# Expert results added into four rows a token by accumulating indirect writes, in place of eight written rows

## The edit

The buffer's rows are used as 4 a token: the even and the odd pairs of experts have 2,048 rows each, and in each the first and the second expert of a pair (the side) have one row a token. The indirect writes now add to what the buffer (zeroed as before) holds. Slots without a token get rows of their own in the unused upper half, and are now written (added) too. Two chunks of the same parity and side may meet in one row, so each indirect write from the sixth on waits until the one five before it has landed. Two parts of 2 MB are read back and summed in place of four.

```diff
         if step == 1:
             V.wait_ge(*meta.at(5 * b + 1))
-            V.tensor_tensor(v[:, 0], o, m.xe7[:, at, :, W8:BASE].rearrange("p e r j -> p (e r) j"),
+            V.tensor_tensor(v, o, m.xe7[:, at, :, W8:BASE].rearrange("p e r j -> p (e r) j"),
                             ALU.mult).then_inc(meta.sem, 1)
-            V.tensor_tensor(v[:, 1], o, m.rank7[:].unsqueeze(1).to_broadcast([P, 3 * n, 8]),
-                            ALU.mult).then_inc(meta.sem, 1)
+            V.tensor_tensor(m.to7[b % 2][:, 0:3 * n], m.at7.rearrange("p b e r -> p (b e r)")[:, q],
+                            m.xe7[:, at, :, BASE].rearrange("p e r -> p (e r)"), ALU.add).then_inc(meta.sem, 1)
...
-            V.tensor_tensor(m.di7[:, q], m.wd7[:, 1, q], m.xe7[:, at, :, BASE].rearrange("p e r -> p (e r)"),
-                            ALU.add).then_inc(meta.sem, 1)
+            V.tensor_tensor(m.di7[:, q], m.to7[b % 2][:, 0:3 * n], m.none7[:, 0:3 * n], ALU.min).then_inc(
+                meta.sem, 1)
...
+            if q >= 5:
+                G.wait_ge(*ysc[(q - 5) % NY].at(16 * ((q - 5) // NY + 1)))
             G.indirect_dma_start(
                 out=m.buf_out, out_offset=bass.IndirectOffsetOnAxis(ap=m.di7[:, q:q + 1], axis=0),
                 in_=m.ye7[q % NY][:], in_offset=None, bounds_check=NONE - 1,
-                oob_is_err=False).then_inc(ysc[q % NY].sem, 16)
+                oob_is_err=True, compute_op=ALU.add).then_inc(ysc[q % NY].sem, 16)
...
-        for n in (3, 2, 1, 0):
-            if n == 3:
+        for n in (1, 0):
+            if n:
                 S.wait_ge(*xt.at(ns))
                 S.wait_ge(*meta.at(5 * batches))
-            if n == 2:
+            else:
                 S.wait_ge(*up.at(ns))
-            if n == 1:
-                S.wait_ge(*down.at(ns))
             landed(chunks - 1 - 3 * n)
...
-        for n in (3, 2, 1):
-            tensor_sum(n)
+        tensor_sum(1)
...
-            if k >= 2:
-                vector_sum(nl + 1 - k)
-        V.wait_ge(*red.at(5))
+            if k == nl:
+                vector_sum(1)
+        V.wait_ge(*red.at(1))
```

More of the change, by code:

```diff
@@ L276, in memory @@
     m.my7i, m.my7 = [a(n, [P, (LAST - FIRST) // 2, 3], dt) for n, dt in (("my7i", I32), ("my7", F32))]
-    m.rank7i, m.rank7 = [a(n, [P, 8], dt) for n, dt in (("rank7i", I32), ("rank7", F32))]
+    m.none7i, m.none7 = [a(n, [P, 6], dt) for n, dt in (("none7i", I32), ("none7", F32))]
+    m.at7i, m.at7 = [a(n, [P, (LAST - FIRST + 3) // 4, 2, 3], dt) for n, dt in (("at7i", I32), ("at7", F32))]
     m.line7, m.chunk7, m.pair7 = [a(n, [P, 2, 8]) for n in ("line7", "chunk7", "pair7")]
@@ L301, in memory @@
     m.ye7 = [a(f"ye7{i}", [P, D]) for i in range(NY)]
-    m.wd7 = a("wd7", [P, 2, 3 * (LAST - FIRST) // 2])
+    m.wd7 = a("wd7", [P, 3 * (LAST - FIRST) // 2])
     m.own7 = [a(f"own7{i}", [P, 6, 8]) for i in range(2)]
-    m.pick7 = [a(f"pick7{i}", [P, 2, 6, 8]) for i in range(2)]
+    m.pick7 = [a(f"pick7{i}", [P, 6, 8]) for i in range(2)]
+    m.to7 = [a(f"to7{i}", [P, 6]) for i in range(2)]
     m.di7 = a("di7", [P, 3 * (LAST - FIRST) // 2], U32)
     assert a.at <= top + 5120
-    a = Room(nc, rest)
-    m.rw7 = [a(f"rw7{i}", [P, NT, 2, D]) for i in range(2)]
-    assert a.at <= rest + 7 * 5120
     a = Room(nc, rest + NW * 5120 + 12 * 2048)
-    m.rw7.append(Room(nc, a.at + NX * 3 * ROW * 4)("rw72", [P, NT, 2, D]))
-    m.rw7.append(a("rw73", [P, NT, 2, D]))
+    m.rw7 = [Room(nc, a.at + NX * 3 * ROW * 4)("rw70", [P, NT, 2, D]), a("rw71", [P, NT, 2, D])]
 def compact_memory(nc, m, at, end):
@@ L3192, in __init__ @@
         self.rw = sig("row_weights", 48)
-        self.places = sig("places", 5)
+        self.places = sig("places", 9)
     def sync(self):
@@ L3212, in gpsimd_places @@
                channel_multiplier=1).then_inc(c.sem, 1)
-        G.iota(m.rank7i[:], pattern=[[2 * P * NT, 4], [1, 2]], base=0, channel_multiplier=0).then_inc(c.sem, 1)
-        G.wait_ge(*c.at(3))
-        G.tensor_copy(m.my7[:], m.my7i[:]).then_inc(c.sem, 1)
-        G.tensor_copy(m.rank7[:], m.rank7i[:]).then_inc(c.sem, 1)
+        G.iota(m.none7i[:], pattern=[[P, 6]], base=NONE // 2, channel_multiplier=1).then_inc(c.sem, 1)
+        G.iota(m.at7i[:], pattern=[[0, (LAST - FIRST + 3) // 4], [2 * P * NT, 2], [0, 3]], base=0,
+               channel_multiplier=0).then_inc(c.sem, 1)
+        G.wait_ge(*c.at(4))
+        G.tensor_copy(m.none7[:], m.none7i[:]).then_inc(c.sem, 1)
+        G.tensor_copy(m.my7[:], m.my7i[:]).then_inc(c.sem, 1)
+        G.tensor_copy(m.at7[:], m.at7i[:]).then_inc(c.sem, 1)
+        for n, b in enumerate((m.at7[:, :, :, 2], m.at7[CAP - P:P, :, :, 1])):
+            G.wait_ge(*c.at(7 + n))
+            G.tensor_scalar(b, b, 1.0, 1.0, ALU.add, ALU.mult).then_inc(c.sem, 1)
+        G.wait_ge(*c.at(9))
     def vector_stats(self, g, x):
@@ L3338, in gpsimd_scatter @@
             if g == 0:
-                G.wait_ge(*self.places.at(5))
+                G.wait_ge(*self.places.at(9))
                 G.wait_ge(*m.zeroed.at(16 * 8))
@@ L3626, in few @@
     ysc = [sig(f"placed{y}", 16 * -(-chunks // NY)) for y in range(NY)]
-    rld, rld_last = [sig(f"load{n}", 16) for n in range(4)], sig("load4", 16)
-    red, x, out = sig("rows_sum", 6), sig("x", 4 * nl + 3), sig("st_out", 16 * 3)
+    rld, rld_last = [sig(f"load{n}", 16) for n in range(2)], sig("load4", 16)
+    red, x, out = sig("rows_sum", 2), sig("x", 4 * nl + 3), sig("st_out", 16 * 3)
     summed, xs = sig("rows_sum_psum", 1), sig("x_by_scalar", 2)
@@ L3771, in tensor_sum @@
         T.wait_ge(*(rld[n] if n else rld_last).at(16))
-        if n == 3:
+        if n:
             T.wait_ge(*ye.at(chunks))
         for j in range(2):
-            first, last = n == 3 and j == 0, n == 0 and j == 1
+            first, last = n == 1 and j == 0, n == 0 and j == 1
             T.matmul(B[6][:], m.ident[:], m.rw7[n][:, 0:2, j, :], start=first, stop=last)
@@ L3798, in scalar_out @@
                 A.wait_ge(*ysc[q % NY].at(16 * (q // NY)))
-            A.activation(m.ye7[q % NY][:], out_bank(q), ACT.Copy, scale=m.wd7[:, 0, q:q + 1]).then_inc(ye.sem, 1)
+            A.activation(m.ye7[q % NY][:], out_bank(q), ACT.Copy, scale=m.wd7[:, q:q + 1]).then_inc(ye.sem, 1)
     def scalar_hidden(s):
@@ L3847, in vector_meta @@
         o = m.own7[b % 2][:, 0:3 * n, :]
-        v = m.pick7[b % 2][:, :, 0:3 * n, :]
+        v = m.pick7[b % 2][:, 0:3 * n, :]
         if step == 0:
@@ L3855, in vector_meta @@
             V.wait_ge(*meta.at(5 * b + 1))
-            V.tensor_tensor(v[:, 0], o, m.xe7[:, at, :, W8:BASE].rearrange("p e r j -> p (e r) j"),
+            V.tensor_tensor(v, o, m.xe7[:, at, :, W8:BASE].rearrange("p e r j -> p (e r) j"),
                             ALU.mult).then_inc(meta.sem, 1)
-            V.tensor_tensor(v[:, 1], o, m.rank7[:].unsqueeze(1).to_broadcast([P, 3 * n, 8]),
-                            ALU.mult).then_inc(meta.sem, 1)
+            V.tensor_tensor(m.to7[b % 2][:, 0:3 * n], m.at7.rearrange("p b e r -> p (b e r)")[:, q],
+                            m.xe7[:, at, :, BASE].rearrange("p e r -> p (e r)"), ALU.add).then_inc(meta.sem, 1)
         if step == 2:
             V.wait_ge(*meta.at(5 * b + 3))
-            V.reduce_sum(m.wd7[:, :, q], v, AX.X).then_inc(meta.sem, 1)
+            V.reduce_sum(m.wd7[:, q], v, AX.X).then_inc(meta.sem, 1)
         if step == 3:
             V.wait_ge(*meta.at(5 * b + 4))
-            V.tensor_tensor(m.di7[:, q], m.wd7[:, 1, q], m.xe7[:, at, :, BASE].rearrange("p e r -> p (e r)"),
-                            ALU.add).then_inc(meta.sem, 1)
+            V.tensor_tensor(m.di7[:, q], m.to7[b % 2][:, 0:3 * n], m.none7[:, 0:3 * n], ALU.min).then_inc(
+                meta.sem, 1)
     def vector_gated(s):
@@ L3874, in vector_sum @@
     def vector_sum(n):
-        r, had = m.rw7[n], m.rw7[3]
+        r = m.rw7[n]
         V.wait_ge(*rld[n].at(16))
@@ L3879, in vector_sum @@
                         ALU.add).then_inc(red.sem, 1)
[L3880 to L3883, removed]
     def vector():
@@ L3904, in vector @@
                 dense.vector_add(q, LAST + q // 2, q % 2, ns + 2 * q, x, lambda t: 4 * (q - 2) + t % 4 + 1 if q >= 2 else 0)
-            if k >= 2:
-                vector_sum(nl + 1 - k)
-        V.wait_ge(*red.at(5))
+            if k == nl:
+                vector_sum(1)
+        V.wait_ge(*red.at(1))
         V.wait_ge(*dense_done(7))
-        V.tensor_tensor(m.X[:, by_vector, :], m.X[:, by_vector, :], m.rw7[3][:, by_vector, 0, :],
+        V.tensor_tensor(m.X[:, by_vector, :], m.X[:, by_vector, :], m.rw7[1][:, by_vector, 0, :],
                         ALU.add).then_inc(x.sem, 1)
         vector_sum(0)
-        V.wait_ge(*red.at(6))
+        V.wait_ge(*red.at(2))
         V.wait_ge(*x.at(4 * nl + 1))
```

## What the kernel has to compute

```python
    def _L3_ffn_ref(hidden_states, gate_w, gate_proj_w, up_proj_w, down_proj_w):
        ...
        x = hidden_states.reshape(-1, h)
        router_logits = x @ gate_w
        routing_weights, selected = jax.lax.top_k(router_logits, K)
        routing_weights = jax.nn.softmax(routing_weights, axis=-1)
        ...
        down = jax.lax.ragged_dot(jax.nn.silu(gate) * up, down_proj_w, group_sizes)
        unsort = jnp.argsort(order)
        out = down[unsort].reshape(-1, K, h)
        out = jnp.sum(out * routing_weights[..., None], axis=1)
        return out.reshape(b, s, h)
    ...
    x = x + _L3_ffn_ref(_layernorm(x, axis=-1), L3_ffn_gate_w, L3_ffn_gate_proj_w, L3_ffn_up_proj_w, L3_ffn_down_proj_w)
```

## Baseline

| what | value |
|---|---|
| time, median of 3 | 658.26 us |
| profiled execution: its time / its span | 658.3 us / 655.6 us |
| TensorE matmul busy | 600.9 us (92%) |
| VectorE, ScalarE, GpSimd busy | 519.9, 427.5, 364.3 us |
| L3932, the indirect writes to `rows_out` | 87, 91.5 us busy on GpSimd |
| queue 1 (plain transfers) | 82.33 MB, 37.5% of 16 DMA engines' span |
| queue 0 (the indirect writes of L3932 and of L3343) | 17.18 MB, 7.1% of 16 DMA engines' span |

### Its profile

How to read it: one execution, slowest core, us unless ns; L and a number is a source line. 1 busy time by engine, 2 the same in 40 slices (tenths; PEclk the granted TensorE clock), 3 DMA queues, 4 the chain that set the end, 5 groups by cost and what they waited for, 6 DMA issues and landing times.

```text
span 655.6 us, 14285 instructions
## 1 busy us (share of the span) xinstructions
PE 600.9 (92%) x4996; PEld 504.7 (77%) x5000; DVE 519.9 (79%) x1534; ACT 427.5 (65%) x1150; POOL 364.3 (56%) x524
## 2 busy tenths in 40 slices
PE   3998989998899978988999999999889999999987
PEld 2987877776578953467888788777669999999963
DVE  6395489999966777968677988976988999999576
ACT  3635568948945348866776666655336999999720
POOL 6615857985610032742454388777751666777730
PEclk9998998999989999999999999989799999999999
DMA  8999312300010014006900012254545999998296
GB/s 305 340 279 272 135 36 89 130 1 2 1 51 1 2 54 188 1 1 207 362 33 1 10 70 69 73 194 140 168 143 213 305 310 317 325 316 288 89 355 251
DMA packets 47700, 100.49 MB, mean 153 GB/s; under 512 B 7390, under 2 KB 27951, under 8 KB 46246
## 3 DMA queue, kind: packets, MB, share of 16 engines
q1 hardware_dynamic: 40374, 82.33, 37.5%
q0 software_dynamic: 7248, 17.18, 7.1%
HBM read 60.04 MB, written 43.12 MB: 157 GB/s over the span
## 4 chain that ended last, share of the span: by engine, by line
PE 56%; DVE 22%; POOL 11%; issue 5%; ACT 4%; DMA 1%; POOLq 0%; DVEq 0%; ACTq 0%
PE bank L349 12%; PE bank L351 11%; PE bank L350 11%; PE bank L2650 4%; PE bank L3693 3%; POOL slots_in L3343 3%; PE bank L2668 2%; DVE st L382 2%; POOL hl L1238 2%; DVE sc6n L2762 2%; DVE HN L402 1%; PE bank L2658 1%; DVE pt L1451 1%; DVE nm L1459 1%; PE bank L3776 1%
## 5 line engine op out<-in xcount | busy, mean ns | idle before, releaser
L3932 POOL DMA_INDIRECT rows_out<-ye,di x87 | 91.5, 1052 | 45.8 <-issue 22.8
L3343 POOL DMA_INDIRECT slots_in<-row,si x64 | 67.9, 1061 | 20.0 <-issue 17.6
L2825 POOL TENSOR_SCALAR p6n<-p6n,ri6n 128x128 f32<-128x128 f32 x120 | 45.4, 394 | 48.4 <-DVE ri6n L2785 48.0
L2715 ACT ACTIVATE p6n<-sc6n,mn6n 128x128 f32<-128x128 f32 x128 | 50.4, 396 | 20.3 <-DVE mn6n L2762 20.3
L349 PE MATMUL bank<-x7h,w7h 128*96 128x192 f32 x232 | 62.9, 271 | 0.0
L351 PE MATMUL bank<-x7h,w7l 128*96 128x192 f32 x232 | 58.6, 253 | 0.0
L350 PE MATMUL bank<-x7l,w7h 128*96 128x192 f32 x232 | 58.4, 252 | 0.0
L349 PE MATMUL bank<-w7h,h7h 96*128 96x256 f32 x164 | 48.6, 296 | 8.2 <-DVE X L3482 5.2
L396 POOL TENSOR_TENSOR rs<-ve,neghalf 128x2 f32<-128x2 f32 x32 | 22.9, 717 | 58.7 <-DVE ve L390 58.4
L3166 DVE TENSOR_TENSOR w7l<-w7f,w7h 128x640 fp32r<-128x640 f32 x60 | 49.5, 825 | 3.3 <-ACT w7h L3161 2.0
L3161 ACT CAST w7h<-w7f 128x640 fp32r<-128x640 f32 x64 | 47.1, 739 | 0.0
(11 more groups left out here) (483 smaller groups left out, 2242.7 us busy)
## 6 DMA issues: line engine op xcount, KB each, us to landing
w7f<-in_w SPq DMA_DIRECT2D x64, 320.0 KB, 4.5
xe<-slots_in SPq DMA_DIRECT2D x29, 432.0 KB, 5.8
slots_in<-zt SPq DMA_DIRECT2D x7, 1728.0 KB, 18.6
rows_out<-zt SPq DMA_DIRECT2D x8, 1024.0 KB, 11.0
rw<-rows_out SPq DMA_DIRECT2D x3, 2048.0 KB, 10.3
w0raw<-in_w SPq DMA_DIRECT2D x3, 768.0 KB
wo<-in_w_o SPq DMA_DIRECT2D x1, 2048.0 KB
raw<-in_w SPq DMA_DIRECT2D x2, 704.0 KB, 10.8
```

The source lines that it names most:

```text
L2715: a = A.activation(m.p6n[q % 5][:, i, :], m.sc6n[q % 3][:, i, :], ACT.Exp, bias=m.mn6n[q % 5][:, i:i + 1], scale=-1.0, accum_out=m.su6n[q ...
L2825: a = G.tensor_scalar(p, p, m.ri6n[q % 5][:, i:i + 1], 1.0, ALU.mult, ALU.mult)
L3343: G.indirect_dma_start(out=m.buf_in, out_offset=bass.IndirectOffsetOnAxis(ap=m.si7[:, t, j:j + 1], axis=0), in_=m.row7[:, t, :], in_offset ...
L3932: G.indirect_dma_start(out=m.buf_out, out_offset=bass.IndirectOffsetOnAxis(ap=m.di7[:, q:q + 1], axis=0), in_=m.ye7[q % NY][:], in_offset= ...
```

## On the chip

Slower: a run takes 5.9% more time than it did.

The changed kernel takes 697.57 us (median of 10 runs, 696.01 to 700.70) against 658.51 us before (10 runs): the ratio is 1.0594, 95% interval 1.0571 to 1.0618. It is 39 us slower. The profiled execution took 698.0 us (658.3 before) with a span of 696.2 us, 40.6 us more than before.

What follows compares the result with a forecast made beforehand. The prediction took TensorE to bound the sparse stage, with DMA transfers close behind. It summed 658 + 13 (writes) + 2 (slots, longer last landing) - 4 (end) = about 669 us, 8 times in 10 between 650 and 696.

Steps and rivals of the forecast that it cites:

- TensorE sets the pace of the sparse stage, with the transfers close behind: Sparse stage: TensorE, busy for all of the 30 us stretch, bounds it; the DMA engines, busy 0.95 of it, come next.
- The addition works through the landing: Indirect writes: if landings become 8 us, writes come 1.6 us apart, 87 x 0.18 = 16 us more.
- 13 after the tiles: Indirect writes: of 16 us more, the eight result tiles absorb a few, leaving 13 us in the sum.
- the threshold: Indirect writes: waiting for the write five before costs nothing while a landing takes under 7.1 us.
- Writing the empty slots too, and a longer last landing, cost 2 us: Indirect writes and end of kernel: slots now written and a longer last landing together add 2 us.
- Reading and writing all slots takes 62 us of all DMA engines: Indirect writes: all engines' time rises from 21 to 62 us, not hidden whole; the weights absorb some 25 us.
- The end gives 3 to 4 us and no more: Closing reads and sums: less traffic may bring the last landing from about 8 to 5.1 us, gaining 3 to 4 us.
- The other side: Whole kernel: landings stay under 7 us, TensorE keeps pace, only the end's gain is left, 654 us; no separate chance given.

## Afterwards

### Why the prediction was wrong

The main cause of the 39 us: an indirect write that adds takes GpSimd 1.61 us in the mean where a plain one takes 1.05, and with the 0.30 us between two, GpSimd needs 1.91 us a write where TensorE delivers a chunk every 1.42. GpSimd becomes the slowest engine of the stage. (1.609 - 1.052) x 87 = 48 us more work; (1.423 - 1.356) x 86 = 6 us of slack takes some of it; what is left is the 42.5 us by which the last write starts later.

Three runs show it. With adding writes as the only change the kernel before took 704.6 us in place of 658.1. With 0.59 us of other GpSimd instructions ahead of each plain write, and no addition at all, it took 694.1 us, while the DMA engines were less busy than before (0.69 against 0.95 of the stretch from 540 to 570 us). The changed kernel with plain writes took 655.6 us.

Point by point:

- *TensorE sets the pace of the sparse stage, with the transfers close behind.* The first half is right. The second named the wrong runner-up. GpSimd, at 1.36 of 1.42 us a write, was the closer in effect: in the kernel before, from 561 us on, only one of its gaps was above 0.31 us, and its last write started 5.8 us after ScalarE had begun the last tile (629.5 against 623.7). Plain copies that brought the DMA share from 0.95 to 1.05 cost the kernel before about 4 us only (662.5 us).
- *The addition works through the landing: 8 us each, five in flight, so 1.6 us a write, 16 us in all, 13 after the tiles.* This is the step that failed. The sum had no term for GpSimd's own instruction: the prediction used the start times and the landings of the writes, and kept their duration on GpSimd (978 to 1,661 ns) without a word. Landings were 6.1 us in the median, not 8, under the 7.1 us that the prediction itself gave as the threshold, and the new wait held GpSimd no longer than its own gap of 0.30 us. Where 13 us were forecast for the writes, the last one started 42.5 us later.
- *Writing the empty slots too, and a longer last landing, cost 2 us.* With plain writes the changed kernel's last write started 3.0 us later than before (632.5 against 629.5); with adding ones the last landing took 8.4 us, and before, the read that waits for it was issued 7.9 us after the last write's start. The term was about right, and small.
- *Reading and writing all slots takes 62 us of all DMA engines where it took 21, and can't be hidden whole.* It took 83 us, more than said, and yet wasn't what bound: with rows of half the length it took 58 us, and the changed kernel still 695.1 us. That leaves the number of packets, 144 a write in both. Against it stands that none of GpSimd's 86 gaps in the changed kernel is over 0.31 us.
- *The end gives 3 to 4 us and no more.* It gave 1.9 us after the last write's start, and 3.7 us in the changed kernel with plain writes (22.4 us against 26.1). The way was another one: the last landing took 8.4 us (672.0 to 680.4), not 5.1, but the read that follows landed in 7.3 us against 10.0. With adding writes part of the gain was lost again in the last sums. TensorE had stood idle for 3.24 us before them, and its granted clock was 0.80 of full speed from 680 us to the end (0.93 from 640 us before), so for a part of that time the lower level of 1.2 GHz: a pair of the same matmuls took 1.91 us at 690.09 and 1.02 us at 648.22 before, and from the first of them to ScalarE's first copy it was 4.6 us, against 2.8.
- *The other side: landings stay under 7 us, TensorE keeps its pace, 654 us.* The first part came true in the median (6.1 us) and the second did not, as the condition was the wrong one. With the addition left out the changed kernel took 655.6 us.
- The range ended at 696, the median is 697.57; the direction, slower by over 1%, was right, for a wrong reason.

The instruction on GpSimd got 0.57 us longer at the least (1,548 against 978 ns), the same for 1,024 and for 512 bytes a row. The Trainium skill, in *DMA: Bandwidth & Descriptors*, section "SWDGE vs HWDGE vs iDMA", says that a GpSimd core computes the descriptors (the orders to the DMA engines) of such a transfer in software, and that accumulating during a DMA is open to this path only. The trace fits that, as the cost lies on GpSimd. One adding write here had 144 packets, a plain one 48. The Trainium skill's section "The descriptor swizzle" on the same page counts, for one transfer of 1 MiB to 128 partitions, 9 write descriptors on each of 16 engines, 8 of data and one of completion. 16 x 9 is 144 too, but the trace counts packets and not descriptors, of a transfer of another kind and size, so no run here shows that they are the same. Whether GpSimd's extra time comes from the packets or from the addition wasn't separated.

### What to carry to other kernels

An indirect DMA has a price on the engine that issues it, and an option such as an addition changes that price even where rows, bytes and landings hardly matter: before moving work "into the DMA", compare the issuing engine's mean time per transfer, its gap included, with the pace of the stage. Take the mean and not the shortest, and look at the gaps: GpSimd was 56% busy over the span and yet had under 0.1 us of slack per write in this stage. And a wait for a buffer that a DMA should have freed doesn't accuse the DMA; look at when that DMA was issued and whether its issuer ever rested.

### What the runs showed that I had not expected

- An adding indirect write of 128 rows holds GpSimd for 1.55 us at least, a plain one for 0.98, each whether all rows are written or a third is skipped; for the adding one it is the same with rows of 1,024 or 512 bytes. It moves in 144 packets, not 48, and its landings are about as fast (6.1 us in the median against 5.9 in the same kernel with plain writes).
- Both kinds vary: plain ones took 0.98 to 1.66 us, with means from 1.05 to 1.13 us in four kernels, adding ones 1.55 to 2.23 us with a mean of 1.61 in the changed kernel. The cause stays open.
- A DMA share of 0.95 wasn't a limit: 318 GB/s became 402 GB/s with plain copies added, at a share of 1.05.
